# Row and column sweeps with a top-2 mixture of experts: 25 token tiles for two row pairs, first regions prepared within the last sweep

**Profiler page.** One profiled execution on the slowest core, in us unless ns is written; L12 is line 12 of the kernel. 1 busy time (PEld: TensorE's weight loads), 2 busy tenths in 40 slices (PEclk: granted clock), 3 DMA queues, 4 the chain that ended last, 5 costly groups with the idle time before them and its releaser, 6 DMA issues.

```text
span 1314.2 us, 32957 instructions
## 1 busy us (share of the span) xinstructions
PE 1277.7 (97%) x11240; PEld 1168.7 (89%) x11240; DVE 758.8 (58%) x1646; ACT 546.9 (42%) x1477; POOL 548.4 (42%) x684
## 2 busy tenths in 40 slices
PE   7999999999998999999999999996999999999997
PEld 5999999999998999999999999995777777777776
DVE  4666665555555222222222222226999999999996
ACT  5455555343334222222200000006767676776763
POOL 1455554000000000000044444445888888888886
PEclk9999999999999999999999999998999999999999
DMA  4122222000000000000011211110010100101011
GB/s 158 53 70 73 64 67 82 0 0 0 0 0 0 0 0 0 0 0 0 0 45 67 67 67 49 64 45 1 27 52 26 51 27 29 48 26 52 26 52 51
DMA packets 15529, 47.44 MB, mean 36 GB/s; under 512 B 2928, under 2 KB 3184, under 8 KB 15472
## 3 DMA queue, kind: packets, MB, share of 16 engines
q1 hardware_dynamic: 15328, 46.28, 10.2%
q10 hardware_dynamic: 144, 0.33, 0.1%
HBM read 31.86 MB, written 14.75 MB: 35 GB/s over the span
## 4 chain that ended last, share of the span: by engine, by line
PE 95%; DVE 2%; ACT 1%; issue 1%; POOL 1%; DMA 0%; DVEq 0%; ACTq 0%; POOLq 0%
PE twin L1046 35%; PE twin L957 28%; PE twin L1108 14%; PE twin L1122 7%; PE twin L1073 6%; PE twin L1089 3%; PE twin L996 2%; PE twin L977 0%; PE twin L984 0%; DMA x_in<-x 0%; DVE tnum L682 0%; DVE act_buf L895 0%; DVE scratch L886 0%; ACT x_in L557 0%; ACT scratch L593 0%
## 5 line engine op out<-in xcount | busy, mean ns | idle before, releaser
L1046 PE MATMUL twin<-kbuf,late 128*128 128x136 f32 (+2 forms) x3940 | 457.8, 280 | 5.0 <-DVE kbuf L797 5.0
L1046 PEld LDWEIGHTS twin<-kbuf,late 128*128 128x128 f32 x3940 | 457.6, 192 | 5.3 <-DVE kbuf L797 5.3
L957 PE MATMUL twin<-parts 128*128 128x384 f32 (+2 forms) x2070 | 380.9, 343 | 3.7 <-DVE act_buf L668 2.2
L957 PEld LDWEIGHTS twin<-parts 128*128 128x128 f32 x2070 | 368.4, 189 | 6.9 <-DVE act_buf L668 2.9
L325 POOL TENSOR_TENSOR act_buf<-kbuf,x_in 128x144 f32 (+1 forms) x198 | 96.8, 489 | 562.5 <-DVE kbuf L803 562.5
L803 DVE SCALAR_TENSOR_TENSOR kbuf<-twin,act_buf 128x144 f32<-128x144 f32 x394 | 121.3, 308 | 336.8 <-PE twin L1046 336.8
L1108 PE MATMUL twin<-em,parts 64*128 64x512 f32 x1404 | 224.4, 424 | 8.5 <-ACT x_in L557 7.5
L556 ACT ACTIVATE x_in<-twin 128x384 f32<-128x384 f32 (+1 forms) x90 | 40.4, 448 | 262.1 <-PE twin L1073 259.9
L1108 PEld LDWEIGHTS twin<-em,parts 64*128 64x128 f32 x1404 | 116.7, 188 | 33.2 <-ACT x_in L557 7.7
L542 ACT ACTIVATE act_buf<-kbuf 128x144 f32 x196 | 63.2, 323 | 167.1 <-DVE kbuf L803 167.1
L695 DVE SCALAR_TENSOR_TENSOR act_buf<-twin,act_buf 128x400 f32 (+1 forms) x70 | 40.2, 575 | 75.6 <-PE twin L957 52.1
(11 more groups left out here) (118 smaller groups left out, 1552.1 us busy)
## 6 DMA issues: line engine op xcount, KB each, us to landing
x_in<-x_col SPq DMA_DIRECT2D x20, 720.0 KB, 4.1
result<-act_buf SPq DMA_DIRECT2D x36, 400.0 KB, 2.9
scratch<-x_tok SPq DMA_DIRECT2D x8, 448.0 KB, 3.3
spare<-x_tok SPq DMA_DIRECT2D x8, 448.0 KB, 3.3
scratch<-x_tok SPq DMA_DIRECT2D x8, 384.0 KB, 3.1
spare<-x_tok SPq DMA_DIRECT2D x8, 384.0 KB, 3.1
x_in<-x SPq DMA_DIRECT2D x3, 400.0 KB, 5.2
x_in<-x SPq DMA_DIRECT2D x2, 200.0 KB, 4.1
```

The costliest lines, as they stand in the source:

```text
L957: last = mm(acc[:, lo:hi], vw[:, k, wpart, si], carry[:, cpart, g, lo + s * BG:hi + s * BG], start=first and si == 0, stop=final and si == ...
L1046: last = mm(banks[CONV[g]][:, lo * BG:hi * BG], hw[:, k, si], kbuf[:, g, lo + s:hi + s].rearrange("p j b -> p (j b)"), start=si == 0, stop ...
```

**Old kernel.**

| what | us |
|---|---|
| median of 3 runs | 1315.49 (1314.47 to 1316.27) |
| the profiled execution's own time | 1316.26 |
| its span in the profile | 1314.2 |
| TensorE busy | 1277.7 (97%) |
| VectorE busy | 758.8 (58%) |
| GpSimd busy | 548.4 (42%) |
| ScalarE busy | 546.9 (42%) |

**Reference program.**

```python
x = x + conv_sweeps(layernorm_over_channels(x))      # 35 + 34 row steps, 99 + 98 column steps
t = tokens(x)                                        # one token per pixel, 64 channels
n = layernorm(t)
p = softmax(n @ router_w + router_b)                 # 8 experts
top_p, top_i = top_k(p, 2); top_p = top_p / sum(top_p)
t = t + sum over the two of top_p * (n @ expert_w[top_i] + expert_b[top_i])
```

**Patch.** Tiles are counted over two row pairs (3200 columns of tokens, 25 tiles without overlap), so that regions have 13 and 12 tiles in turn. The first four regions take their tiles from the first two blocks in another order: tiles with late columns first, which the last sweep (it runs from the last column to the first) finishes early. Regions 0 and 1 are turned to tokens, and region 0 is prepared altogether, within the last 28 steps of the last sweep; for that its last steps are unrolled on all engines, and the token buffers move from x_in into a buffer of their own and into squares. All regions are unrolled on all engines. The schedule tables are new, one for each parity of the region. The last region has its own kinds of tiles (for three of them no GpSimd addition, TensorE sums all 8 experts), groups of 2 tiles at its end, and one store for each group.

```diff
-        FILL_CT, FILL_TB = [[7, 0, 1, 2, 3], [4, 7, 0, 1, 3]], [5, 2, 5, 2, 5]
+        EARLY_CT, EARLY_TB = [2, 3, 7], [4, 5]
-        ACT_TILES = (4, 6)
-        COPY_TILES = (0, 1, 2, 5, 10, 11, 12)
+        ACT_TILES = [(4, 6), (4, 6)]
+        COPY_TILES = [(0, 1, 2, 5, 10, 11, 12), (0, 1, 2, 5, 10, 11)]
+        LAST_ACT, LAST_COPY, LAST_WHOLE = (1, 4, 7, 9), (), (3, 6, 11)
...
+        BC = 3
+        BLOCK = 2 * REG // TN
+        def early_and_late(b):
+            return [[b * BLOCK + t for t in range(BLOCK) if (t // TC % 2 == 1 or t // TC == 8) == want] for want in (True, False)]
+        (EARLY0, LATE0), (EARLY1, LATE1) = (early_and_late(b) for b in range(2))
+        REGIONS = [EARLY0, EARLY1[:-1], LATE0 + EARLY1[-1:], LATE1]
+        for b in range(2, HP // 2):
+            REGIONS += [list(range(b * BLOCK, b * BLOCK + BLOCK // 2 + 1)), list(range(b * BLOCK + BLOCK // 2 + 1, (b + 1) * BLOCK))]
+        NR = len(REGIONS)
+        FIRST_W = min(t * TN % (REG // G) // BG for r in REGIONS[0:2] for t in r)
...
+        def groups(r):
+            tiles, found = REGIONS[r], [[0, 1]]
+            for k in range(1, len(tiles)):
+                most = QUAD // 2 if r == NR - 1 and k >= 2 * QUAD else QUAD
+                if tiles[k] == tiles[k - 1] + 1 and found[-1][1] - found[-1][0] < most:
+                    found[-1][1] = k + 1
+                else:
+                    found.append([k, k + 1])
+            return found
...
+        def result(r, p):
+            return twin[(tile_no(r) + p + 1) % 2]
...
+        S0 = 2 * W - 2 - 28
+        FRONTS = [(0, c) for c in range(NCH[0])] + [(1, c) for c in range(NCH[1])]
+        TURN_STEP = [0, 1, 2, 3, 4, 9, 10, 11, 12]
+        BACK_STEP = [4, 5, 6, 7, 8]
+        VAR_STEP = [1, 2, 3, 4, 5, 10, 11, 12, 13]
+        SCALE_STEP = [2, 3, 4, 5, 6, 11, 12, 13, 14]
+        LOW_STEP = [5, 6, 7, 8, 9]
+        GATE_STEP = [(8, 0), (9, 0), (10, 1), (11, 1), (12, 1), (13, 1), (14, 0), (14, 1), (15, 0), (15, 1), (16, 0), (16, 1),
+                     (17, 0), (17, 1), (18, 0), (18, 1), (19, 0)]
...
         (SyncE)
-            def store(j):
-                sp.wait_ge(s_o, 2 + GROUPS * (j + 1))
+            for j in sorted(range(HP - 1), key=stored_after):
+                sp.wait_ge(s_o, 2 + stored_after(j))
                 for g in range(G):
                     sp.dma_start(out[j, :, g], cols[:, j, g]).then_inc(s_out, 16)
...
+            for g, (lo, hi) in enumerate(groups(NR - 1)):
+                end = (REGIONS[NR - 1][hi - 1] + 1) * TN - (HP - 1) * REG
+                sp.wait_ge(s_o, 2 + group_no(NR - 1) + g + 1)
+                sp.dma_start(flat[:, begin:end], act_buf[:, (HP - 1) * REG + begin:(HP - 1) * REG + end]).then_inc(s_out, 16)
+                begin = end
         (VectorE)
+            def col_step(u, w, also=None):
                 for g in range(G):
                     dve.wait_ge(s_hm[g], u)
                     dve.wait_ge(s_cb[g], u)
                     nc.vector.scalar_tensor_tensor(kbuf[:, g], banks[CONV[g]][:, 0:NH].rearrange("p (j b) -> p j b", j=HP), 0.0,
                                                    cols[:, :, g, w], ALU.max, ALU.add).then_inc(s_k[g], 1)
+                    if also is not None:
+                        also(g)
...
+            for u in range(S0, 2 * W - 2):
+                def also(g):
+                    for m, step in enumerate(VAR_STEP):
+                        if (step, 0) == (u - S0, g):
+                            square_sums(*FRONTS[m])
+                    for c, step in enumerate(LOW_STEP):
+                        if (step, 1) == (u - S0, g):
+                            second_part(0, c, EARLY_TB[c % 2])
+                    for k, step in enumerate(GATE_STEP):
+                        if step == (u - S0, g):
+                            softmax(0, k)
+                col_step(u, 2 * W - 2 - u, also)
         (TensorE)
-            with pe.Fori(W, 2 * W - 2) as u:
+            with pe.Fori(W, S0) as u:
                 col_step(u, 1)
+            pe.wait_ge(s_em, 9)
+            for u in range(S0, 2 * W - 2):
+                col_step(u, 1)
+                for m, step in enumerate(TURN_STEP):
+                    if step == u - S0:
+                        tokens(*FRONTS[m], EARLY_CT[m % 3])
+                for c, step in enumerate(BACK_STEP):
+                    if step == u - S0:
+                        channels(0, c, EARLY_TB[c % 2])
-            for g in range(G):
-                pe.wait_ge(s_cb[g], 2 * W - 1)
-            for c in range(NCK):
-                tokens(0, 0, c, FILL_CT[0][c])
...
-            region(0, 0, 1, 2)
-            for i in range(1, HP // 2 - 1):
-                region(2 * i - 1, 1, 2 * i, 2 * i + 1)
-                region(2 * i, 0, 2 * i + 1, 2 * i + 2)
...
+            for r in range(NR):
+                region(r, r + 1 if r + 1 < NR else None, r + 2 if r + 2 < NR else None)
```

More of the change, by code:

```diff
@@ L122, in metaformer_kernel @@
         QUAD = 4
[L123 to L128, removed]
-        bias_row = banks[LOG][:, 2 * NSM + 3 * NG:2 * NSM + 3 * NG + E]
[L132 to L144, removed]
@@ new lines, in metaformer_kernel, with tile_no, chunk_no, back_no @@
+        NGR = [len(groups(r)) for r in range(NR)]
+        def tile_no(r):
+            return sum(NT[:r])
+        def chunk_no(r):
+            return sum(NCH[:r])
+        def back_no(r):
+            return sum(NBK[:r])
+        def group_no(r):
+            return sum(NGR[:r])
+        def act_tiles(r):
+            return LAST_ACT if r == NR - 1 else ACT_TILES[r % 2]
+        def copy_tiles(r):
+            return LAST_COPY if r == NR - 1 else COPY_TILES[r % 2]
+        def whole_tiles(r):
+            return LAST_WHOLE if r == NR - 1 else ()
@@ new lines, in gated_with_act, with pool_tiles, act_gates, stored_after @@
+        def gated_with_act(r):
+            return act_tiles(r) + copy_tiles(r)
+        def pool_tiles(r, p):
+            return tile_no(r) + sum(k not in whole_tiles(r) for k in range(p + 1))
+        def act_gates(r, p):
+            return sum(len(gated_with_act(k)) for k in range(r)) + sum(a <= p for a in gated_with_act(r))
+        def stored_after(j):
+            last = max((r, k) for r in range(NR) for k, (lo, hi) in enumerate(groups(r))
+                       if any(j * REG < (t + 1) * TN and t * TN < (j + 1) * REG for t in REGIONS[r][lo:hi]))
+            return group_no(last[0]) + last[1] + 1
@@ new lines, in metaformer_kernel, with stage_of, stage, stage_age @@
+        bias_row = banks[LOG][:, 2 * NSM + 3 * NG:2 * NSM + 3 * NG + E]
+        def stage_of(n):
+            k = n % (2 * BLOCK)
+            return k % 6 if k < 30 else (k - 30) % 5
+        def stage(r, p):
+            return gated[stage_of(tile_no(r) + p)]
+        def stage_age(r, p):
+            n = tile_no(r) + p
+            return next(d for d in range(1, 2 * BLOCK) if stage_of(n - d) == stage_of(n))
+        def result(r, p):
+            return twin[(tile_no(r) + p + 1) % 2]
+        def tiles_of(c, r):
+            return range(TC * c, min(TC * (c + 1), NT[r]))
@@ L150, in later, with back_of, tokens_of @@
+        def back_of(c, r):
+            return range(BC * c, min(BC * (c + 1), NT[r]))
+        def tokens_of(r, lo, hi):
+            t = REGIONS[r][lo]
+            return act_buf[:, t * TN:(t + hi - lo) * TN]
         def later(n):
@@ L345, in pair_sums @@
[L345 to L350, removed]
+            for k in range(UNROLLED, NBLK):
+                pool.wait_ge(s_xc[k % 2], 16 * (k // 2 + 1))
+                for i in range(COLS):
+                    u, w = k * COLS + W - 1 + i, W - 1 - k * COLS - i
+                    for g in range(G):
+                        if w > 0:
+                            pool.wait_ge(s_k[g], u + 1)
+                            nc.gpsimd.tensor_tensor(cols[:, :, g, w], kbuf[:, g], x_blk[:, k % 2, i, g], ALU.add).then_inc(s_cb[g], 1)
+                        else:
+                            t = cols[:, :, g, 0]
+                            nc.gpsimd.tensor_tensor(t, t, x_blk[:, 1, COLS - 1, g], ALU.add).then_inc(s_cb[g], 1)
+                        for m, step in enumerate(SCALE_STEP):
+                            if step == u - S0:
+                                scale_tokens(*FRONTS[m], half=g)
@@ L592, in gate_odd, with region @@
                 for e in range(E):
-                    last = act.activation(stage(slot, p)[:, e, C:P], twin[(TILES * slot + p) % 2][:, 1, e * C:(e + 1) * C],
-                                          ACT.Copy, scale=gate[slot][:, 2 * p + 1, e:e + 1])
+                    last = act.activation(stage(r, p)[:, e, C:P], result(r, p)[:, 1, e * C:(e + 1) * C],
+                                          ACT.Copy, scale=gate[r % 2][:, 2 * p + 1, e:e + 1])
                 last.then_inc(s_ga, 1)
-            def region(j, slot, now, front):
-                for p in range(TILES):
+            def region(r, now, front):
+                q = r % 2
```

(194 more changed lines are left out.)

374 lines of the change are left out of this document (153 added, 221 removed).

**Outcome.** Change in run time: -2.7%.

The changed kernel takes 1280.61 us (median of 4 runs, 1279.53 to 1280.89), the kernel before 1315.88 us beside it. The ratio is 0.9732 with a 95% interval of 0.9717 to 0.9747: 35.3 us faster. The forecast was 27.5 us, so the time lies near the lower end of the range.

The account below looks back on a forecast made before the run. TensorE was taken to set the pace in the column sweep and again in the expert stage, with a wait between; savings of 10.5 + 15 + 2 = 27.5 us led from 1315.5 to 1288 us, range 1279 to 1298.

Parts of the forecast that it names:

- the fill: Between column sweep and first expert matmuls: engines wait for one another 20.4 us; moving its work saves about 10.5 us.
- the end: Behind the last addition, where a whole half region is stored: small stores and less GpSimd work may give 2 us.
- 10.5 + 15 + 2: Savings in us claimed for the gap behind the sweep, the fewer tiles, and the kernel's last stretch; together 27.5 us.
- TensorE's share: In the last 28 sweep steps: TensorE has no room, so turning 25 and 13 tiles adds 9.9 us in full.
- A dropped tile: Expert stage: 234 tiles become 225, counted as 9 x 1.65 = 15 us; the mean was 1.74 us a tile.
- The way to the other side: Unrolled streams and new tables delay VectorE or GpSimd: regions grow 1.6 us, sweep stalls, about 1319 us; chance slower 0.04.

**Why the prediction was right, and where its sizes were off.**

The main cause of the 35.3 us: the preparation of the first regions no longer stands between the sweep and the experts, and there are 9 tiles fewer. With the preparation put back behind the sweep the kernel took 1295.49 us (14.9 more than 1280.61), and with 8 of the 9 tiles put back it took 1301.71 us (21.1 more). That these add up to 36.0 us, nearly the whole gain, is partly chance, since the 8 tiles put back cost more than all nine had given. Read from the same places in the traces of both kernels, the fill gave 15.7 us, all nine tiles 17.3 and the end 1.8; 0.9 lie ahead of the column sweep, in stages that are alike. The mechanisms were those of the forecast (10.5 + 15 + 2); of its three terms two were too small, the fill's above all.

**The fill was priced at 10.5 us and was worth 14.9.** The forecast took the fill as 20.4 us, from the last copy-back of GpSimd at 886.39 to the first expert matmul at 906.80, and took off 9.9 us of TensorE's work that moves into the sweep. Three things were mis-sized.

- TensorE's share: the forecast used 0.93 us for three tiles turned to tokens, from the expert stage, and 0.49 for three turned back, the duration of a row in the fill. In the changed kernel the sweep goes on 0.74 and 0.32 us after them, because the end of a matmul overlaps the next one's start. The 28 sweep steps take 72.3 us instead of 64.7, that is 7.6 more and not 9.9. The Trainium skill says the same in "TensorE: Matmul & The Clock Gate", section "Step-by-step: what each phase is for": the drain of one matmul overlaps the fill of the next, so a stream costs less than the sum of single latencies. This trace agrees, 0.74 against a row of 0.90 in the sweep. But start to start is not the same everywhere: in the expert stage the three tiles take 0.93 even so, 902.99 to 903.92, with matmuls on 64 rows before and behind them, while in the sweep they stand among matmuls on all 128 rows. That this difference of the neighbours is the reason was not tested. The trace of before had the better row: in the fill, 22 tiles were turned one behind the other, 44 records in 5.63 us, or 0.77 for three tiles (second row here).

```profile
857.78 27.64 PE L1046 MATMUL twin<-kbuf,late 128*128 128x136 f32 x238
...
887.47 5.63 PE L1073 MATMUL twin<-cl_w,act_buf 128*128 128x144 f32 x44 [2.05 <-POOL act_buf L342]
```

- The start of the fill: TensorE's last sweep matmul ended at 885.42 (857.78 + 27.64, first row above), not at 886.39. That is where the experts can begin now, so the fill was 21.4 us.
- The clock. In the kernel before TensorE was idle from about 899 to 907 us, and came back at a granted clock of 0.50, that is at 1.2 GHz. These are windows of that kernel:

```profile
899.00:901.00 2.00, 0.27 (x3) 0.06 (x1) 1.88 (x6) 1.89 (x5) 0.00 (x0) 0.84 0.00 0
901.00:903.00 2.00, 0.00 (x0) 0.00 (x0) 1.86 (x6) 0.04 (x1) 0.00 (x0) 0.50 0.00 0
...
907.00:909.00 2.00, 2.00 (x10) 1.62 (x12) 1.25 (x4) 1.13 (x4) 2.00 (x5) 0.50 0.00 0
909.00:911.00 2.00, 2.00 (x11) 0.97 (x11) 0.95 (x2) 1.15 (x3) 1.63 (x3) 0.60 0.00 0
911.00:913.00 2.00, 1.66 (x15) 0.99 (x13) 1.81 (x5) 0.70 (x3) 0.61 (x1) 1.00 0.00 0
```

 From the first expert matmul to the first chunk turned to tokens in region 0 the kernel before took 919.64 - 906.80 = 12.8 us; in the changed kernel, where TensorE comes straight from the sweep, it takes 903.06 - 891.76 = 11.3 at a clock of 1.00. Most of these 1.5 us show in one place: twelve expert matmuls one behind the other took 2.93 us there, from 906.80, and take 1.67 in the changed kernel, from 893.13. The forecast had left this out, though the page of before shows the dip in that slice. The Trainium skill describes this gate in "TensorE: Matmul & The Clock Gate", section "What's actually happening": the array runs at half rate after idling and at full rate after being busy. The trace agrees.

21.4 - 7.6 + 1.5 = 15.3 us, against 14.9 with the preparation put back behind the sweep. They agree this closely partly by chance: by the traces about 1 us of the 14.9 lies ahead of the column sweep, and 2.4 us of the shorter fill did not return with the preparation; they come from other parts of the change, which no run separates.

**A dropped tile was priced at 1.65 us, a little under the mean of 1.74, and the steady stage gave 2.45.** A pair of regions took 45.18 us before and takes 42.73 now. With the 13th tile back and the old tables it took 45.02, so 2.29 us go with the tile and the tables made for 12 tiles, and 0.16 with the rest. The mis-sized step is the use of the mean. The tile that goes is dearer than the mean: it is of the kind that TensorE sums with 16 small transposes instead of 8, and it had a chunk of its own for turning and turning back. Added up from start to start in TensorE's timeline, a steady pair has, against the kernel before, 1.1 us less of expert matmuls, 0.7 less of sums, and 0.7 less of turning and turning back. TensorE loses 25 of 557 matmul records with it, 4.5%, and the pair gets 5.1% shorter by it (2.29 of 45.02). That TensorE is what had to get shorter was tested: six expert matmuls more in each region added 1.38 us to TensorE's work in a pair and lengthened it by 1.40, while a VectorE operation more in each region, 1.20 us in a pair, lengthened it by 0.42. VectorE is nearly as full (41.32 of 42.80 us), so a change that relieved TensorE alone might soon have met it; the dropped tile relieved both.

**Part of that was lost again in the first four regions.** From the first chunk turned to tokens in region 0 to the same point of region 4 the changed kernel takes 991.61 - 903.06 = 88.55 us, and two steady pairs would be 2 x 42.73 = 85.46. These regions take their tiles in threes, so their sums come in groups of three, and VectorE has 17 additions for their 50 tiles where it has 14 in steady regions. TensorE, which never waits in a steady pair, stands idle for 1.9 us in these two (43.56 of 44.53 and 43.07 of 44.02 us busy), 1.4 of them in two waits for such additions; the longer one:

```profile
936.46 0.46 PE L1234 MATMUL twin<-ident,spare 64*128 64x64 f32 x8 [0.71 <-DVE act_buf L1006]
```

With 13 tiles and the old tables put back the loss is still there (95.1 us for two pairs of 45.02), so neither the new tables nor the 12 tiles make it; that it is the order was not tested by itself. The last two tiles gave less as well: from the first chunk turned in region 14 to the last addition 3.3 us instead of 4.9. So 9 tiles did not give 9 x 2.45 = 22 us but 17.3, and the forecast's 15 came closer to the total than its price of a tile deserved. That was luck.

**The end was priced at 2 us, and 1.8 came, but from one of its two parts; the number is right by luck.** The smaller stores shorten the stretch behind the last addition from 3.9 to 2.1 us. The last region's own kinds of tiles, which were to relieve GpSimd, gave nothing: with ordinary kinds in their place the kernel took 1281.33 us, 0.7 more, while the stretch from region 14 (where its first chunk is turned to tokens) to the last addition was 70.39 us against 71.11, and to the span's end 73.5 against 73.2. No run put the old stores back, so that the 1.8 us come from the stores is read from the traces (five of six with the new stores show 2.1 to 2.2, the one with ordinary kinds 3.1) and not tested.

**The way to the other side did not occur.** The forecast feared that unrolled streams and new tables would make each region 1.6 us longer and stall the sweep. A region of 13 tiles takes 22.50 us, as before (22.59), and the sweep's steps still start every 2.31 us plus the moved work.

**What to carry to other kernels.**

Work moved into a stage that one engine fills costs that engine's time from start to start there, not the durations of its rows. Take the distance to the next instruction's start from a full stretch where it stands among the same kind of work: three tiles took 0.93 us in the expert stage and 0.74 in the sweep. The same holds for work that an experiment adds: six matmuls with a row of 0.90 us added 0.69. When a tile is dropped, price the very tile and the partly filled chunk that goes with it, rather than the mean. And where an engine waits long between two full stages, look at its granted clock behind the wait: closing the gap gives back more than the gap.

**What the runs showed of the hardware that was not expected.**

The same three tiles turned to tokens took TensorE 0.74 us from start to start within the sweep and 0.93 in the expert stage, at a granted clock of 1.00 in both.

Of two nearly full engines, the one that is busy for all of the time passes on all of what is added, and the other still passes on a part. TensorE, busy for 42.80 of 42.80 us in a pair of regions, passed on the whole of the added work (1.40 for 1.38 us), and VectorE, busy for 41.32 of 42.80, a third (0.42 of 1.20 us), although its room of 1.5 us was larger than what was added. Nearly all of it was one wait of TensorE, 0.36 us in a pair. Room in the mean of a stage is not room at the place where the work is put.

With the preparation behind the sweep, the granted clock fell twice in 25 us (to 0.50 in the window from 896 to 898, and to 0.56 from 908 to 910), each time behind a stretch in which TensorE had little to do, and was at 1.00 in between.
